# Self attention of a decoder: who copies the context, the order of the value projections, and the place of a table load

## The diff under test

Three things are moved, and nothing is computed otherwise. The copy of the context out of PSUM goes from VectorE, where it stands behind the second masked chunk, to ScalarE, between the first and the second gate. On PE the second value projection goes ahead of the second values. On ScalarE the table of the logarithm is loaded by an instruction of its own ahead of the last values' read, and the first logarithm goes behind that read.

```diff
@@ PE body
                     if S:
                         v_projected(s, par, 0, F)
+                        v_projected(s, par, 1, F)
                     if V:
                         values(v, other, 1)
-                    if S:
-                        v_projected(s, par, 1, F)
-                    if V:
                         values_turned(v, 1)
@@ VectorE
-                def context_read(o):
-                    dv.wait_ge(s_cTp, o + 1)
-                    nc.vector.tensor_copy(cxT[:, :, :].rearrange("p k t -> p (k t)"), pb[:, 0:KD * T])\
-                        .then_inc(s_cT, 1)
-
...
                     if S:
                         masked(s, 1)
-                    if O:
-                        context_read(o)
                     if F:
                         q_biased(f, 0)
@@ ScalarE
+                def context_read(o):
+                    ac.wait_ge(s_cTp, o + 1)
+                    nc.scalar.copy(cxT[:, :, :].rearrange("p k t -> p (k t)"), pb[:, 0:KD * T]).then_inc(s_cT, 1)
+
...
                     if V:
-                        for n in range(NPT):
-                            gate(v, other, n)
+                        gate(v, other, 0)
+                    if O:
+                        context_read(o)
+                    if V:
+                        gate(v, other, 1)
+                        gate(v, other, 2)
...
                     if S:
                         sigmoid(s, par, 4)
                         sigmoid(s, par, 5)
-                        logarithm(s, par, 0)
+                        nc.scalar.preload_act_table_set("natural_log_exp_and_others")
                     if V:
                         values_read(v, 3)
+                    if S:
+                        logarithm(s, par, 0)
                     if F:
                         qT_read(f, other)
```

## What the kernel has to compute

```python
def _L0_attn_ref(X, Wq, bq, Wk, bk, Wv, bv, sink_scalars, v_nulls, Wo, bo):
    q = (X @ Wq + bq).reshape(B, T, H_TOT, DH).transpose(0, 2, 1, 3)   # 64 heads of 16
    v = (X @ Wv + bv).reshape(B, T, H_TOT, DH).transpose(0, 2, 1, 3)
    k_base = (X @ Wk + bk).reshape(B, T, N_HEAD, DH).transpose(0, 2, 1, 3)
    k = jnp.tile(k_base, (1, N_BR, 1, 1))
    q = _rope(q)
    k = _rope(k)
    scores = jnp.einsum('bhtd,bhsd->bhts', q, k) * ATTN_SCALE
    key_self = jnp.clip(jnp.sum(k * k, axis=-1), 1e-06, None)
    denom = jnp.sqrt(key_self)[:, :, None, :]
    w = jax.nn.softplus(scores / denom)
    w = jnp.where(causal[None, None], w, 0.0)
    w = w * jax.nn.sigmoid(SCALE * w)
    alpha = 1.0 / (jnp.sum(w, axis=-1, keepdims=True) + sinks + 1e-06)
    context = jnp.einsum('bhts,bhsd->bhtd', w * alpha, v) + sinks * alpha * v_nulls[None, :, None, :]
    context = context.reshape(B, N_BR, N_HEAD, T, DH).transpose(0, 1, 3, 2, 4).reshape(B, N_BR, T, C)
    return jnp.mean(context @ Wo + bo, axis=1)
...
x = _layernorm(x + _L0_attn_ref(x, ...), axis=-1)   # then five more parts
```

## Baseline

| | before |
|---|---|
| median of 3 runs | 2447.04 us |
| profiled execution, its time | 2446.64 us |
| its span in the profile | 2444.7 us |
| PE busy, share of the span | 2053.4 us, 84% |
| VectorE (DVE) busy | 1348.3 us, 55% |
| ScalarE (ACT) busy | 1119.6 us, 46% |
| GpSimd (POOL) busy | 475.6 us, 19% |
| one turn of the self attention, 308.89 to 336.09 | 27.20 us: PE 21.99 busy, DVE 21.50, ACT 19.47, POOL 16.14 |
| granted TensorE clock in that turn | 1.00 |

### One profiled run, no edit

One profiled execution on the slowest core, in us unless ns is written; L12 is line 12 of the kernel. 1 busy time (PEld: TensorE's weight loads), 2 busy tenths in 40 slices (PEclk: granted clock), 3 DMA queues, 4 the chain that ended last, 5 costly groups with the idle time before them and its releaser, 6 DMA issues. The chain is left out here.

```text
span 2444.7 us, 48336 instructions
## 1 busy us (share of the span) xinstructions
PE 2053.4 (84%) x17362; PEld 1270.4 (52%) x17363; DVE 1348.3 (55%) x3264; ACT 1119.6 (46%) x2404; POOL 475.6 (19%) x535
## 2 busy tenths in 40 slices
PE   1788778769999996777769999999999999964991
PEld 0444445445666664544435555555555556553671
DVE  1687787734555554478864555555555555541223
ACT  0666777634555552345543444445454445420110
POOL 2566556410000001144430000000000000003002
PEclk9899999959999996999989999999999999977996
DMA  6000000003120000000000000000000000044102
GB/s 160 1 2 1 0 0 0 2 14 99 32 89 29 18 6 1 1 1 0 0 6 7 7 7 12 6 6 6 6 6 6 6 12 1 1 163 156 35 28 60
DMA packets 50461, 60.82 MB, mean 25 GB/s; under 512 B 9849, under 2 KB 44974, under 8 KB 49918
## 3 DMA queue, kind: packets, MB, share of 16 engines
q1 hardware_dynamic: 47366, 53.74, 7.1%
q0 software_dynamic: 3008, 5.91, 0.8%
HBM read 51.11 MB, written 8.52 MB: 24 GB/s over the span
## 5 line engine op out<-in xcount | busy, mean ns | idle before, releaser
L1998 PE MATMUL la_side<-la_wkv,la_inT 128*128 128x512 f32 (+1 forms) x512 | 243.9, 599 | 0.0
L2276 ACT COPY la_pT<-la_pPT 128x400 f32<-128x400 f32 x246 | 121.9, 496 | 259.0 <-PE la_pPT L2029 258.5
L1986 PE MATMUL la_side<-la_inT,la_wkv 128*128 128x461 f32 x512 | 225.6, 565 | 0.8 <-ACT la_inT L2251 0.8
L2166 DVE CUSTOM_DVE_ANT_0 la_pr<-la_pS,la_mb 100x461 f32<-100x461 f32 x256 | 148.1, 636 | 132.5 <-PE la_pS L2016 132.5
L2267 ACT ACTIVATE la_pr<-la_pr,la_nm 100x461 f32<-100x461 f32 x256 | 172.4, 680 | 0.0
L2340 POOL TENSOR_TENSOR la_xb<-io_X,la_bo 100x256 f32<-100x256 f32 x16 | 11.7, 729 | 786.6 <-DVE io_X L2155 786.6
L1018 DVE TENSOR_REDUCE ca_nm<-ca_pS 100x2 f32<-100x722 f32 x128 | 116.2, 908 | 85.9 <-PE ca_pS L905 84.1
L2029 PEld LDWEIGHTS la_pPT<-io_ident,la_pr 100*128 100x128 f32 x984 | 110.1, 141 | 102.5 <-issue 97.5
L2128 DVE COPY la_v<-la_side 128x512 f32<-128x512 f32 (+1 forms) x128 | 88.3, 690 | 131.1 <-PE la_side L1998 129.7
L1090 ACT ACTIVATE ca_pr<-ca_pS,ca_nm 100x361 f32<-100x361 f32 x256 | 129.8, 560 | 64.6 <-DVE ca_nm L1018 62.8
L2029 PE MATMUL la_pPT<-io_ident,la_pr 100*128 100x100 f32 x984 | 125.5, 249 | 1.4 <-issue 1.4
(11 more groups left out here) (359 smaller groups left out, 4219.4 us busy)
## 6 DMA issues: line engine op xcount, KB each, us to landing
rf_w<-in_L_ffn_W SPq DMA_DIRECT2D x16, 1024.0 KB, 14.3
ca_cn<-in_ctx SPq DMA_DIRECT2D x16, 256.0 KB, 2.7
far_cn<-in_ctx SPq DMA_DIRECT2D x16, 256.0 KB, 2.7
rows_in<-io_zero SPq DMA_DIRECT2D x20, 128.0 KB, 4.5
rb_xr<-rows_in POOLq DMA_DIRECT2D x20, 128.0 KB, 2.3
rows_out<-rb_yr SPq DMA_DIRECT2D x20, 128.0 KB, 1.7
ea_wcT<-in_t_L_ffn_conv_W SPq DMA_DIRECT2D x1, 2048.0 KB
la_wkv<-in_L_xattn_Wkv SPq DMA_DIRECT2D x1, 2048.0 KB
```

What stands on the lines that cost most here:

```text
L1986: last = nc.tensor.matmul(pf[:, 0:SK], wkv[:, k, e * P:(e + 1) * P], inT[:, k, :], start=k == 0, stop=k == KD - 1)
L1998: last = nc.tensor.matmul(pf[0:keys[c], :], inT[:, k, c * P:c * P + keys[c]], wkv[:, k, o:o + 512], start=k == 0, stop=k == KD - 1)
L2166: ins = nc.vector.tensor_tensor_reduce(out=pr[m % 4][:, e, 0:SK], in0=pS[0:T, 2 * (m % 2) + e, 0:SK], in1=mb[b][:, :], scale=-1.0, scalar= ...
L2276: nc.scalar.copy(pT[m % 2][:, e, :], src[:, 0:NC * T]).then_inc(s_PT, 1)
```

## Expected

The prediction took the self attention's 27.2 us turn to be bound by hand-overs among PE, ScalarE and VectorE. Gain 1.0 us less 0.6 us, table nothing, left 0.4 us in some 14 turns: 2441.5 us, from 2430 to 2450.

## Timing with the edit

Run time stayed within half a per cent, down by 0.48%.

The changed kernel takes 2439.83 us (median of 11 runs, 2428.49 to 2442.80), the kernel before 2450.77 us in the same series (11 runs, 2441.94 to 2454.58). The ratio is 0.9952, with a 95% interval of 0.9937 to 0.9967: faster by 0.48%; the two medians lie 10.9 us apart.

The account below looks back on a forecast made before the run.

Parts of the forecast that it names:

- The time: Whole kernel: 2441.5 us forecast, 5 to 6 us saved, range 2430 to 2450 us.
- no difference beyond 0.3%: Whole kernel: within 0.3% of the time before, chance 0.48; faster by more 0.40, slower 0.12.
- The ring: Self attention loop: hand-overs among PE, ScalarE and VectorE make the 27.2 us turn; afterwards PE waits for ScalarE's first values.
- The early copy: ScalarE, context copied behind the first gate: first values read at 315.85 instead of 316.85, gain about 1.0 us a turn.
- The order of the projections: PE, both value projections first: ScalarE's second read is no longer covered, about 0.6 us a turn lost.
- The table: ScalarE, logarithm table loaded first: last read about 1.2 us sooner, worth about nothing a turn; load not made twice.
- The sum: Self attention loop: some 0.4 us a turn left, in some 14 turns, 5 to 6 us.

## Afterwards

### Why the prediction was right in its time and wrong in its terms

A turn of the loop (27.20 us before, counted from the start of ScalarE's gates to the next) is set by waits that PE, ScalarE and VectorE hand round in a ring. The main cause of the 0.48% is that the context leaves PSUM sooner, so that PE's output projection, and all values behind it, no longer stand behind VectorE's softplus and masks: PE's wait of 2.30 us a turn went down to 0.26. That move alone took 0.86% off (2424.79 us, ratio 0.9914). It is the moment that counts and not the engine: with the copy still on VectorE, but ahead of its first mask, the ratio was 0.9909. The new order of the two value projections then took a third to nearly half of it back: the ratio was 0.9944 with the early copy and the order, 0.9952 with all three parts.

- **The time.** 2441.5 us was predicted and 2439.83 us measured, inside the range of 2430 to 2450. But the forecast was 5.5 us off a time before of 2447.04 us, and the measured medians lie 10.9 us apart (2450.77 before); no difference beyond 0.3% was held likeliest, and the kernel is faster by more than that.
- **The ring.** That the waits between the engines set the turn, and that ScalarE's first read of values becomes the next bound, was right: after the change PE waits 1.02 us for that read.
- **The early copy, put at 1.0 us a turn.** This term was mis-sized: alone it is worth about 1.75 us (27.20 to 25.36-25.56). The copy lengthens ScalarE's gates by only 0.22 us (302.65 to 306.89 is 4.24 us, and it was 4.02), as it overlaps its neighbours, and not by 0.35, so the first values are read 1.24 us sooner and not 1.0. With the copy alone PE turns the first values 1.47 us sooner, as it stands ready, where it was still at scores before, and the rest of the chain gains a little more: ScalarE reads the third values 1.63 us sooner and begins the fifth sigmoid 1.71 us sooner. VectorE's product with alpha ahead of that sigmoid's mask took 0.43 us, and 0.80 before.
- **The order of the projections, put at 0.6 us lost.** The mechanism was right and the size was not: with the copy early it costs about 0.8 us a turn without the table (25.36-25.56 to 26.23-26.30) and about 1.15 with it (25.36 to 26.5). PE's uncovered wait for ScalarE's read is 0.61 us, as forecast. The other part was not foreseen: VectorE's product with alpha now starts 0.33 us behind a GpSimd operation and takes 1.24 us instead of 0.48, so the mask behind it comes later and ScalarE's fifth sigmoid waits 0.39 us for it, where it waited for no mask. So the price hangs on where that product falls beside GpSimd. With the copy left late on VectorE and the table first, the product took 0.81 us without the new order and 0.46 with it, and the order cost next to nothing (26.29 and 26.34 us). The Trainium skill, "SBUF — State Buffer", section "Who interferes with whom", states that a VectorE instruction with two SBUF inputs contends with a GpSimd instruction that reads SBUF, and that the order of issue decides who blocks; the traces agree for this pair: where VectorE is first its product takes 0.48 us and GpSimd's operation 1.49, where GpSimd is first they take 1.24 and 1.29. They differ for a GpSimd power of 100 x 16 elements, which reads SBUF too: in the changed kernel it lasts from 310.86 to 313.77, and a product that starts inside it at 311.43 takes 0.42 us.
- **The table, held worth nothing for the ring.** This step failed as it was put. It said that softplus can start sooner, and followed that no further, because ScalarE works without a wait from the fifth sigmoid to the gates. ScalarE does so, in 9.80 us in both kernels (326.29 to 336.09 before), though the rows that it named don't hold that stretch. But the earlier last read lets VectorE's softplus end about 0.9 us sooner, and the context copy stands behind softplus. With the table's part alone the turn is 26.29 us at the full clock, 0.9 us shorter; with the order and the table, and the copy left on VectorE, the kernel is as fast as with all three (0.9951 and 0.9952). Only once the copy is early by itself is the table worth nothing: 25.36 with it against 25.36 to 25.56, and beside the new order 0.2 to 0.3 us worse. That the load isn't made twice was right: the three lines of table loads have 16 each.
- **The sum.** The early copy's 1.0 less the order's 0.6 made 0.4 us a turn; 1.75 less 1.15 made 0.6 to 0.7. Both terms were put at little more than half of their size, and that the two errors nearly cancel is luck. The number of turns, some 14, was right: 14 turns of 0.68 us are 9.5 of the 12.4 us by which the self attention ended sooner. Most of the rest lies in its last two turns, which gained 1.1 and 1.35 us, and in one turn that took 28.78 us at a clock of 0.94 in the kernel before.

What stays open: the new order was not run alone, so its price with the copy late and no early table is not known. Nor is it settled why the granted clock falls in some turns and not in others.

### What to carry to other kernels

In a ring of engines look for the wait that holds the most work behind it, and ask which instructions stand ahead of its releaser in that engine's order: moving one short copy forward, on the same engine, gave as much as moving it to another engine. Two repairs of one wait don't add up, so each part of a change is worth running alone; here the copy alone was faster than the whole change.
```profile
489.00:515.60 26.60, 19.64 (x296) 15.25 (x294) 5.94 (x23) 4.43 (x7) 1.24 (x2) 0.50 0.00 1
```

The same last turn took about 25 us at 0.50 and 18 us at 0.88, as the steps between the last two outputs show (25.14 and 17.95 us). That is as much as ten turns gain. From the last gates to the self attention's last write the kernel before and the four kernels with the table instruction took 30.7 to 31.0 us at 0.50 to 0.56; the three with the copy early and no table instruction took 24.0 to 26.7 us at 0.69 to 0.86. With the copy alone 4.1 of the 28.4 us by which the self attention ended sooner lie there. There is one profile of each, so whether it goes with the kernel or with the run is not settled.
